# A bank of its own for each fill in the first and last body, and queries and keys stored by part

**Profile.** One profiled execution on the slowest core, in us unless ns is written; L12 is line 12 of the kernel. 1 busy time (PEld: TensorE's weight loads), 2 busy tenths in 40 slices (PEclk: granted clock), 3 DMA queues, 4 the chain that ended last, 5 costly groups with the idle time before them and its releaser, 6 DMA issues.

```text
span 1377.4 us, 54650 instructions
## 1 busy us (share of the span) xinstructions
PE 1247.2 (91%) x21768; PEld 771.4 (56%) x21768; DVE 1079.6 (78%) x3006; ACT 970.7 (70%) x2479; POOL 595.1 (43%) x544
## 2 busy tenths in 40 slices
PE   7468999999999999999999999999999972999996
PEld 3223545555555555555555555555555531999996
DVE  8377878988888897979898988888899813677774
ACT  5215868777877778787777777877777770677774
POOL 1152324445453545444444445353521132566664
PEclk9577999999999999999999999999999995999998
DMA  7154223232405050505142232405050052333331
GB/s 178 45 97 64 65 41 70 59 79 50 105 24 122 7 125 20 109 37 93 52 76 70 59 86 43 107 22 122 16 116 3 25 163 66 95 105 105 105 103 49
DMA packets 70383, 102.51 MB, mean 74 GB/s; under 512 B 14828, under 2 KB 59875, under 8 KB 69710
## 3 DMA queue, kind: packets, MB, share of 16 engines
q1 hardware_dynamic: 60992, 78.68, 26.3%
q0 software_dynamic: 8416, 20.22, 5.0%
q10 hardware_dynamic: 762, 0.55, 0.1%
HBM read 60.96 MB, written 39.00 MB: 73 GB/s over the span
## 4 chain that ended last, share of the span: by engine, by line
PE 64%; DVE 17%; ACT 8%; issue 4%; DMA 4%; SPq 2%; POOL 1%; POOLq 0%; ACTq 0%; DVEq 0%
PE psum L983 31%; PE psum L1058 11%; DVE half_max L856 9%; PE psum L1113 7%; PE psum L1123 6%; PE psum L988 6%; ACT arena L610 3%; DMA arena<-in_x_t_dram 2%; DVE stats L720 1%; DVE rows L778 1%; SPq L404 1%; ACT q_full L598 1%; ACT q_part L598 1%; PE psum L1002 1%; DVE values L766 1%
## 5 line engine op out<-in xcount | busy, mean ns | idle before, releaser
L856 DVE TENSOR_REDUCE half_max<-psum 128x1 f32<-128x373 f32 x1536 | 762.3, 537 | 149.9 <-PE psum L983 144.6
L610 ACT ACTIVATE arena<-psum 128x373 f32<-128x373 f32 (+1 forms) x1536 | 671.9, 488 | 224.5 <-PE psum L983 209.7
L983 PE MATMUL psum<-k_rows,arena 96*32 96x373 bf16 x6144 | 517.2, 330 | 15.4 <-DMA k_rows<-k_parts_dram 7.9
L983 PE MATMUL psum<-arena,k_rows 98*32 98x373 bf16 x6144 | 514.6, 327 | 11.1 <-DMA arena<-max_rows 6.5
L1058 PE MATMUL psum<-arena,values 128*32 128x373 f32 (+1 forms) x3072 | 312.8, 479 | 0.4
L983 PEld LDWEIGHTS psum<-arena,k_rows 98*32 98x32 bf16 x6144 | 174.5, 96 | 168.0 <-ACT arena L610 74.7
L983 PEld LDWEIGHTS psum<-k_rows,arena 96*32 96x32 bf16 x6144 | 172.9, 97 | 159.3 <-DVE half_max L856 66.9
L508 POOL DMA_INDIRECT routed_rows_dram<-rows,pos_i x96 | 96.1, 1001 | 314.9 <-DVE tok_id L849 203.5
L548 POOL DMA_INDIRECT out_dram<-arena,slot_id x102 | 122.6, 1202 | 81.9 <-DVE arena L951 64.3
L1058 PEld LDWEIGHTS psum<-arena,values 128*32 128x32 f32 (+1 forms) x3072 | 97.9, 111 | 22.3 <-issue 3.8
L532 POOL TENSOR_TENSOR rstd<-var_eps,minus_half 128x6 f32<-128x6 f32 x16 | 21.5, 1346 | 200.0 <-DVE var_eps L732 200.0
(11 more groups left out here) (155 smaller groups left out, 1438.9 us busy)
## 6 DMA issues: line engine op xcount, KB each, us to landing
arena<-q_parts_dram SPq DMA_DIRECT2D x192, 93.2 KB
k_rows<-k_parts_dram SPq DMA_DIRECT2D x192, 93.2 KB
arena<-routed_rows_dram SPq DMA_DIRECT2D x102, 130.0 KB
q_parts_dram<-q_part SPq DMA_DIRECT2D x16, 559.5 KB, 3.2
k_parts_dram<-k_part SPq DMA_DIRECT2D x16, 559.5 KB, 3.4
arena<-in_x_t_dram SPq DMA_DIRECT2D x3, 703.1 KB, 14.1
seq<-in_w_dram SPq DMA_DIRECT2D x1, 2048.0 KB, 8.6
seq<-in_w_dram SPq DMA_DIRECT2D x8, 256.0 KB, 6.8
```

Of the source, the lines that this page charges most:

```text
L610: nc.scalar.activation(probs[0:kn(kt), G % N_P, j, :], st_bank[s % N_ST][0:kn(kt), 0:HALF], ACT.Exp).then_inc(s_exp, 1)
L856: nc.vector.tensor_reduce(half_max[:, m:m + 1], mx_bank[m % N_MX][:, 0:HALF], AX.X, ALU.max)\
L983: last = nc.tensor.matmul(dst[n:n + m], weights[:, n:n + m], moving, start=start, stop=stop)
```

**Starting point.**

| | us |
|---|---|
| median of 3 runs (lowest, highest) | 1381.52 (1380.21, 1384.26) |
| the profiled execution, its span | 1380.22, 1377.4 |
| busy: PE (TensorE matmul) | 1247.2 (91%) |
| busy: DVE (VectorE) | 1079.6 (78%) |
| busy: ACT (ScalarE) | 970.7 (70%) |
| busy: POOL (GpSimd) | 595.1 (43%) |

**Computes.**

```python
h = tdnn_batchnorm(x)                                    # 5 taps, relu, batch norm
h = h + attn(layernorm(h), Wq, Wk, Wv, Wo)               # softmax over all 746 keys, in each head
xf = layernorm(h)
e = argmax(xf @ Wr + br)                                 # one expert per row, gate 1
h = h + (relu(xf @ W1[e] + b1[e]) @ W2[e] + b2[e])
```

**Modification.** In body -2 the fills go round eight PSUM banks, in body 16 round seven, and each drain waits for the drain before it; in all other bodies the one bank stays. Queries and keys are stored by part, six stores in place of two, each after the instruction that makes its part. The loads of the queries' first half of the heads wait for the query stores alone, the loads of each key part for the store of that part. In body -2 the second and third key parts are stored after the query loads have been issued. The diff, cut to its core (the drains that are left out change as `copy_out` does, the fills as `V` does):

```diff
+        FRONT_BANKS, TAIL_BANKS = (0, 1, 2, 3, 4, 5, 6, 7), (7, 0, 1, 2, 3, 4, 5)
...
-        s_qk_w = sem("s_qk_w")
+        s_q_w = sem("s_q_w")
+        s_k_w = [sem(f"s_k_w{n}") for n in range(3)]
...
+        def bank(i, task, part):
+
+            n = fill(i, task, part) - fills_before(i) - 1
+            if is_body(i, FIRST_BODY):
+                return psum[:, n % len(FRONT_BANKS), :]
+            if is_body(i, LAST_BODY):
+                return psum[:, TAIL_BANKS[n % len(TAIL_BANKS)], :]
+            return misc
+
+        def bank_free(engine, i, task, part):
+
+            ahead = {FIRST_BODY: len(FRONT_BANKS), LAST_BODY: len(TAIL_BANKS)}.get(i, 1)
+            wait(engine, s_free, max(fill(i, task, part) - ahead, fills_before(i)))
+
+        def in_turn(engine, i, task, part):
+
+            if is_body(i, FIRST_BODY) or is_body(i, LAST_BODY):
+                wait(engine, s_free, fill(i, task, part) - 1)
...
-            def load_group(par, g):
-                for dst, src, parts in ((q_rows, q_dram, Q_PARTS), (k_rows, k_dram, K_PARTS)):
-                    for n, part in enumerate(parts):
+            def load_parts(par, g, name, wanted):
+                dst, src, parts = {"Q": (q_rows, q_dram, Q_PARTS), "K": (k_rows, k_dram, K_PARTS)}[name]
+                for n, part in enumerate(parts):
+                    if part in wanted:
                         sp.dma_start(dst[par][DH * n:DH * (n + 1), GH * g:GH * (g + 1), 0:L],
                                      src[64 * g:64 * (g + 1), part, :].rearrange("(h j) t -> j h t", j=DH))\
                           .then_inc(s_ld[g], 16)
 
+            def store_q(i):
+                for part in range(3):
+                    if part == 0:
+                        sp.wait_ge(s_free, fill(i, "Q", 1))
+                    else:
+                        sp.wait_ge(s_split, (i + 2) * 6 + part + 1)
+                    sp.dma_start(q_dram[:, part, :], q_part[:, part, :]).then_inc(s_q_w, 16)
+
+            def store_k(i, part):
+                if part == 0:
+                    sp.wait_ge(s_free, fill(i, "K", 1))
+                else:
+                    sp.wait_ge(s_split, (i + 2) * 6 + part + 4)
+                sp.dma_start(k_dram[:, part, :], k_part[:, part, :]).then_inc(s_k_w[part], 16)
+
+            def load_first_heads(i, par):
+                sp.wait_ge(s_q_w, (i + 2) * 48 + 48)
+                load_parts(par, 0, "Q", (0, 1, 2))
+                for part in range(3):
+                    if is_body(i, FIRST_BODY) and part > 0:
+                        store_k(i, part)
+                for part in range(3):
+                    sp.wait_ge(s_k_w[part], (i + 2) * 16 + 16)
+                    load_parts(par, 0, "K", (part,))
 
             def body(i, par):
                 if live(i, 1):
                     wait(sp, s_st, i * STEPS if live(i, -1) else 0)
-                    load_group(1 - par, 1)
+                    load_parts(1 - par, 1, "Q", (0, 1, 2))
+                    load_parts(1 - par, 1, "K", (0, 1, 2))
...
                     wait(sp, s_ld[1], (i + 2) * 192)
-                    sp.wait_ge(s_split, (i + 2) * 6 + 3)
-                    sp.dma_start(q_dram, q_part[:, :, :]).then_inc(s_qk_w, 16)
-                    sp.wait_ge(s_split, (i + 2) * 6 + 6)
-                    sp.dma_start(k_dram, k_part[:, :, :]).then_inc(s_qk_w, 16)
+                    store_q(i)
+                    for part in range(1 if is_body(i, FIRST_BODY) else 3):
+                        store_k(i, part)
                 if live(i, 2):
                     if live(i, 0):
                         sp.wait_ge(s_st, scores(i, STEPS // 2 - 1))
-                    sp.wait_ge(s_qk_w, (i + 2) * 32 + 32)
-                    load_group(par, 0)
+                    load_first_heads(i, par)
...
             def copy_out(i, name, part, dst):
 
                 act.wait_ge(s_misc, fill(i, name, part))
-                nc.scalar.copy(dst, misc[:, 0:3 * D]).then_inc(s_free, 1)
+                in_turn(act, i, name, part)
+                nc.scalar.copy(dst, bank(i, name, part)[:, 0:3 * D]).then_inc(s_free, 1)
...
+                dst = (full[:, :] if k == 0 else part[:, 0, :])[:, HALF * half:HALF * (half + 1)]
                 if k == 0:
-                    act.wait_ge(s_misc, fill(i, name, bank))
-                    wait(act, s_qk_w, (i + 2) * 32)
-                last = nc.scalar.activation(dst, misc[:, 0:HALF], ACT.Identity, bias=bias[:, 0:1], scale=scale)
+                    act.wait_ge(s_misc, fill(i, name, half))
+                    in_turn(act, i, name, half)
+                    if name == "Q":
+                        wait(act, s_q_w, (i + 2) * 48)
+                    else:
+                        for n in range(3):
+                            wait(act, s_k_w[n], (i + 2) * 16)
+                last = nc.scalar.activation(dst, bank(i, name, half)[:, 0:HALF], ACT.Identity, bias=bias[:, 0:1], scale=scale)
...
-            def transposes(part, src):
+            def transposes(to, part, src):
                 for n in range(3):
-                    last = nc.tensor.transpose(misc[:, D * n:D * (n + 1)], src(3 * part + n), ident[:, :])
+                    last = nc.tensor.transpose(to[:, D * n:D * (n + 1)], src(3 * part + n), ident[:, :])
                 return last
 
             def task(i, par, name, part):
 
-                wait(pe, s_free, fill(i, name, part) - 1)
+                bank_free(pe, i, name, part)
+                to = bank(i, name, part)
                 if name == "V":
                     for n in range(3):
                         t = 3 * part + n
-                        last = quad(misc[:, D * n:D * (n + 1)], xn_t[:, D * t:D * (t + 1)], wv_sb[:, :])
+                        last = quad(to[:, D * n:D * (n + 1)], xn_t[:, D * t:D * (t + 1)], wv_sb[:, :])
...
             def body(i, par):
+                if is_body(i, LAST_BODY):
+                    pe.wait_ge(s_exp, B * STEPS)
+                    pe.wait_ge(s_red, B * STEPS)
                 for s in range(STEPS):
```

More of the change, by code:

```diff
@@ L589, in max_out, with q_or_k @@
                 nc.scalar.copy(max_rows[g][:, :], misc_b[0:2 * GH, 0:L]).then_inc(s_free, 1)
-            def q_or_k(i, name, bank, k):
+            def q_or_k(i, name, half, k):
                 full, part, bias, scale = {"Q": (q_full, q_part, bq4, SCALE), "K": (k_full, k_part, bk_sb, 1.0)}[name]
-                dst = (full[:, :] if k == 0 else part[:, 0, :])[:, HALF * bank:HALF * (bank + 1)]
+                dst = (full[:, :] if k == 0 else part[:, 0, :])[:, HALF * half:HALF * (half + 1)]
                 if k == 0:
-                    act.wait_ge(s_misc, fill(i, name, bank))
-                    wait(act, s_qk_w, (i + 2) * 32)
-                last = nc.scalar.activation(dst, misc[:, 0:HALF], ACT.Identity, bias=bias[:, 0:1], scale=scale)
+                    act.wait_ge(s_misc, fill(i, name, half))
[6 more added lines that the diff above has]
+                last = nc.scalar.activation(dst, bank(i, name, half)[:, 0:HALF], ACT.Identity, bias=bias[:, 0:1], scale=scale)
                 if k == 1:
@@ L747, in maxima, with normalise @@
                   .then_inc(s_max, 1)
-            def normalise(i, r, c, bank, k):
-                o = misc[:, 0:3 * D].rearrange("p (n c) -> p n c", c=32)
-                n = 2 * c + bank
+            def normalise(i, r, c, half, k):
+                o = bank(i, f"OT{c}", half)[:, 0:3 * D].rearrange("p (n c) -> p n c", c=32)
+                n = 2 * c + half
                 if k == 0:
-                    dve.wait_ge(s_misc, fill(i, f"OT{c}", bank))
+                    dve.wait_ge(s_misc, fill(i, f"OT{c}", half))
+                    in_turn(dve, i, f"OT{c}", half)
                     nc.vector.reciprocal(r_den[:, n, :], o[:, :, DH]).then_inc(s_den, 1)
@@ L765, in bias_values @@
                 dve.wait_ge(s_misc, fill(i, "V", k))
+                in_turn(dve, i, "V", k)
                 nc.vector.tensor_tensor(
                     values[(i + 2) % 3][:, 3 * k:3 * (k + 1), :, 0:DH],
-                    misc[:, 0:3 * D].rearrange("p (t h d) -> p t h d", t=3, h=H),
+                    bank(i, "V", k)[:, 0:3 * D].rearrange("p (t h d) -> p t h d", t=3, h=H),
                     bv_bc[:, :].rearrange("p (h d) -> p h d", h=H).unsqueeze(1).to_broadcast([128, 3, H, DH]), ALU.add)\
@@ L774, in residual @@
                 dve.wait_ge(s_misc, fill(i, "PROJ", k))
+                in_turn(dve, i, "PROJ", k)
                 if k == 0:
@@ L778, in residual @@
                 nc.vector.tensor_tensor(
-                    rows[:, 3 * k:3 * (k + 1), 0:D], misc[:, 0:3 * D].rearrange("p (t d) -> p t d", t=3),
+                    rows[:, 3 * k:3 * (k + 1), 0:D], bank(i, "PROJ", k)[:, 0:3 * D].rearrange("p (t d) -> p t d", t=3),
                     seq[:, bass.ds(r * LP + 3 * D * k, 3 * D)].rearrange("p (t d) -> p t d", t=3), ALU.add)\
@@ L789, in router @@
                     dve.wait_ge(s_misc, fill(i, "LOGIT", 0))
```

(33 more changed lines are left out.)

**Forecast.** TensorE was taken as nearly always busy outside the attention stage's ends. Gains of 5.7 + 3.2 + 2.1 + 4.8 = 15.8 us, less about 1.8 for added waits and issues, left 14.0, or 1367.5 us, between 1362.5 and 1373.5.

**Effect.** New time over old: 0.9841, so faster.

The kernel with the change takes 1358.04 us (median of 8 runs, 1356.26 to 1359.80), the kernel before 1380.44 in the same comparison (8 runs). The ratio is 0.9841, with a 95% interval from 0.9826 to 0.9857: about 22 us less. The profiled execution took 1356.40, its span is 1354.4, which is 23.0 shorter than before.

A forecast was written before the change was run, and what follows sets the result against it.

The forecast's parts named there:

- the step that looked for gains at the ends alone: Whole kernel: TensorE is nearly always busy outside the attention stage's two ends, so gains come only there, in four pieces.
- The first body (body -2), 5.7 forecast: First body: 3.3 us from fills with a bank each, 1.0 from transposes, 1.4 from sooner loads; together 5.7.
- The projections, forecast at 7.2 us: First body: four fills of 1.51 back to back, then two drains, about 1.1; 7.2 us instead of 10.5, saving 3.3.
- The two pairs of transposes: First body, ahead of the query and key fills: each pair loses one drain of about 0.5 us, 1.0 saved.
- The 1.4 for sooner loads: First body: loads no longer wait 2.84 us for the whole key store, but run at transfer rate; 1.4 us counted.
- Bodies -1 and 0, 5.3 forecast: TensorE's waits for the maxima, 3.9 and 2.1 us: loads some 3 us sooner take away 3.2 and 2.1.
- The last body, 4.8 forecast: Last body: 4.3 us off eight fills and drains, 0.5 off the two transposes before the router; together 4.8.
- the eight fills, forecast 4.3: Last body: eight fills and drains take 12.8 us; dependences leave about 8.4, so 4.3 goes.
- the two transposes before the router: Last body: these transposes lose 0.5 us.
- Bodies between, a loss of 1.8 forecast: Bodies between the ends: four more ScalarE semaphore waits each on key drains, and more SP issues, cost about 1.8 us.
- The other side: Added waits cost about 0.3 us each, 1.2 in each of 15 bodies, 18 in all; time about 1384; slower given 0.02.

**Why the prediction was right in direction and too small.**

The change made the kernel 22.4 us faster (1380.44 to 1358.04), where 14.0 was forecast. The main cause is what the forecast named: at both ends of the attention stage fills and drains no longer alternate on one bank, which alone saved 12.6 us, and the queries and keys go through memory by part, which alone saved 7.7. What failed is the step that looked for gains at the ends alone and summed them at the durations of the kernel before: TensorE's clock did not stay the same, in body 1 above all. Piece by piece, from the stretches of the two profiled executions, the forecast is about 8.9 us short: 2.0 in the first body, 0.4 in bodies -1 and 0, 2.9 in body 1, 1.8 in the last body, and 1.8 for a loss that did not come. About half of that is the clock: 2.9 in body 1, 1.3 at the two projections of the last body and a part of 1.1 at the projections of the first.

- *The first body (body -2), 5.7 forecast.* From the first transpose to the first row maximum the stretch went from 37.49 to 29.77 us, 7.7 less; this execution began that stretch 0.8 later than the one before, which hid part of it in the span. Two sizes were off. The projections, forecast at 7.2 us from first matmul to last drain, took 6.1: the 32 query matmuls, back to back, took 2.71 us, and the 32 key matmuls 1.54, because the clock rose while they ran (mean granted 0.78 over the projections, before 0.50); ScalarE's four drains, one behind the other, then set the end. The two pairs of transposes were forecast to lose one drain of 0.5 each; they lost 0.9 each, since the handover around the drain went as well: both fills of a pair take 1.51 us together, where the second used to start 1.44 after the first. The 1.4 for sooner loads was right: 15.7 us from the last drain to the first maximum became 14.2.
- *Bodies -1 and 0, 5.3 forecast* for the waits of 3.9 and 2.1 us for the maxima. Measured 2.6 and 3.0, 5.7 together. That the sum fits is partly luck: in body -1 1.1 us of the wait stayed, and body 0 gave 0.9 more than its wait; there TensorE ran at half clock after the first scores for about 7 us instead of 10. Storing by part alone gave 3 us in body 0 but lengthened body -1 by 1.4; banks and parts are needed together there.
- *Nothing was forecast for body 1*, and it gave 2.9 us. This is the step that failed most: the wait of 2.1 us before it was priced at its own length. The rest of its price came after it, at half the clock, from 177 to 183 us. With idle transposes put into that same wait in the kernel before, and the wait itself left, body 1 fell from 67.49 to 64.37 us. Either half of the change alone was enough for this: body 1 took 64.38 with the banks alone and 64.67 with the stores by part alone.
- *The last body, 4.8 forecast.* Measured 6.6 (21.16 to 14.60): 5.7 at the eight fills, forecast 4.3, and 0.8 at the two transposes before the router, forecast 0.5. The order of what waits for what was right; the term was too small because the fills were taken at their old durations. Before, the clock fell to 0.50 after the first three fills, each behind a pause of 0.7 us; with a bank for each fill it stays at 1.00, and each of the two projections takes 0.86 instead of 1.51. Filling those pauses with idle transposes on the one bank gave 2.4 us in the eight fills; so, with the clock counted first, it is 2.4 of the 5.7 there, and fills that no longer wait for drains are the other 3.3.
- *Bodies between, a loss of 1.8 forecast* for ScalarE's added waits and SP's added issues. No row gave this price, and there was no loss: bodies 2 to 15 took 884.6 us, before 885.6. That they took less is not clear of noise: over the five kernels measured the stretch varied up to 887.7.
- *The other side*, added waits that eat the gain at 1.2 us a body, did not happen: from body 2 on a body takes 64.4 us with the change, and 64.4 to 65.1 before.

The Trainium skill, "TensorE: Matmul & The Clock Gate", section "Loop structure matters more than you think", says that a long wait for a transfer between matmuls loses the clock, and that copying results out of PSUM on VectorE does not, where the next matmuls follow immediately. The wait of 2.1 us before body 1 agrees with the first: the granted clock went from 1.00 to 0.50 behind it. The last body of the kernel before lies outside the second: there each fill waited for the copy, and with pauses of about 0.7 us for drains by VectorE and ScalarE the granted clock fell from 1.00 to 0.50 after three of them.

**What to carry to other kernels.**

Price a pause of TensorE by what follows it as well as by its length: look at the granted clock in the microseconds after it, and add what the stretch at half speed cost. A pause can be tested by itself, with idle matmuls in it, before anything is moved. Where one buffer is a chain of fill and drain, give each fill its own at the places where no other work hides the chain; elsewhere it can stay.

**What the runs showed of the hardware.**

Before body 1 the granted clock fell after the pause, not in it: TensorE stood still for 2.1 us at 1.00, worked on for 1.3 us at about full speed, and then ran at 0.50 for about 6 us while it was fully busy. In the kernel with the banks alone it paused for 0.4 us at the same place, and the clock stayed at 1.00. A low clock near a long pause need not come from it: in body -1 of the kernel before the clock was at 0.50 from about 105 us on, 3 us before the wait of 3.9 us began, after TensorE had been busy for 4.1 of the 6 us from 100 to 106.

A store of 186.5 KB landed 2.0 us (queries) and 2.3 us (keys) after its issue in the median, one of 559.5 KB took 3.2 and 3.4: a third of the bytes saves about a third of the time. The Trainium skill, "DMA: Bandwidth & Descriptors", section "Anatomy of one DMA — SWDGE (gpsimd) path", gives a fixed cost of about 2.0 us plus bytes at 436 GB/s, fitted on another issue path; an estimate by it is 2.4 and 3.3 us, and the medians here are near it.
